# Routing without filler products, gates computed from x2, and the last sums in halves

## What was changed

It makes these edits together:

- The four keep_busy calls of the routing (14, 4, 8 and 12 products of 512 columns) are gone.
- TensorE turns x2 in place of n2. VectorE subtracts mean times the column sums of the gate weights from the products, then multiplies by the inverse deviation and adds the bias. The column sums come from six new products, ahead of the first query and key products of attention.
- ScalarE copies the turned blocks before it computes the root of the same pass.
- VectorE makes the low part of chunk 0 after oh0, and that of chunk 2 after the low parts of the gathered tokens.
- The last sums go by halves of 384 columns in a new order; the product with the first half starts when that half's low part is there; the addition for block 4's other tokens comes after the low parts; ScalarE issues half of the output's stores.

```diff
+FIN_ORDER = ((0, 0), (1, 0), (2, 0), (0, 1), (1, 1), (2, 1), (3, 0), (3, 1), (4, 0), (4, 1))
-NORM_BUSY, GATE_BUSY, RANK_BUSY, CHOICE_BUSY = 14, 4, 8, 12
...
             for c in range(C):
+                if c:
+                    h2_turned(c - 1)
+                if c == C - 1:
+                    h2_turned(c)
                 root_of()
-                if c >= 1:
-                    h2_turned(c - 1)
-            h2_turned(C - 1)
...
+            for c in range(C):
+                a.wait_ge(s_fin, FIN_ORDER.index((c, 1)) + 1)
+                r0, r1 = PARTS[1]
+                a.dma_start(tok(out)[r0:r1, c, :], base[r0:r1, c, :]).then_inc(s_out, 16)
...
+            step(dve.tensor_tensor(shift_, down(mv2[:, :, 0]), across(gbias[:, E:2 * E]), ALU.mult))
             d.wait_ge(s_gate, 1)
...
+            step(dve.tensor_tensor(lg, ps[0:P, 2, 0:C * E].rearrange("p (c e) -> p c e", e=E), shift_, ALU.subtract))
+            step(dve.tensor_tensor(lg, lg, down(rstd2[:, :]), ALU.mult))
+            step(dve.tensor_tensor(lg, lg, across(gbias[:, 0:E]), ALU.add))
...
-            split_lo(0, 0)
             d.wait_ge(s_rank, 1)
...
             d.wait_ge(s_oh0, C)
+            split_lo(0, 0)
...
             split_lo(1, 0)
-            split_lo(2, 0)
             d.wait_ge(s_eh, 1)
...
+            split_lo(2, 0)
...
+            for c in range(C - 1):
+                others_y(c)
             for half in range(2):
                 d.wait_ge(s_yh, half + 1)
...
+            others_y(C - 1)
             d.wait_ge(s_yin, C)
+            for n, (c, half) in enumerate(FIN_ORDER):
+                d.wait_ge(s_sel, n + 1)
+                bv = base[:, c, half * HB:(half + 1) * HB]
+                dve.scalar_tensor_tensor(bv, ps[0:P, LAST_BANK[c] + half, 0:HB], wtok[:, c:c + 1], bv,
...
+            pe.wait_ge(s_wgs, 1)
+            for m in range(DC):
+                ins = mm(ps[0:P, 6, E:2 * E], one[:, :].broadcast_to((128, P)), wgs[:, m, :], start=m == 0, stop=m == DC - 1)
             ins.then_inc(s_gb, 1)
...
-            held = front_w[1][0]
-            keep_busy(NORM_BUSY, held[:, 0:128], held[:, 0:512], 3)
-            turn_n2(C - 1)
+            turn_x2(C - 1)
             gate_products(C - 2)
-            keep_busy(GATE_BUSY, held[:, 0:128], held[:, 0:512], 3)
             gate_products(C - 1).then_inc(s_gate, 1)
-            keep_busy(RANK_BUSY, held[:, 0:128], held[:, 0:512], 3)
...
-            keep_busy(CHOICE_BUSY, held[:, 0:128], held[:, 0:512], 4)
             pe.wait_ge(s_oh0, C)
+            pe.wait_ge(s_n2, C)
...
+            for half in range(2):
+                for c in range(3):
+                    bias_y(c, half)
+                pe.wait_ge(s_yl, half + 1)
+                for c in range(3):
+                    spread_y(c, half).then_inc(s_sel, 1)
+            for c in range(3, C):
                 for half in range(2):
+                    if c == C - 1:
+                        pe.wait_ge(s_fin, FIN_ORDER.index((0, half)) + 1)
                     bias_y(c, half)
+                    spread_y(c, half).then_inc(s_sel, 1)
```

More of the change, by code:

```diff
@@ L135, in build @@
         wgs = sb("wgs", [128, DC, E], F32)
-        gbias = sb("gbias", [P, E], F32)
+        gbias = sb("gbias", [P, 2 * E], F32)
+        one = sb("one", [128, 1], F32)
+        mv2 = sb("mv2", [P, C, 2], F32)
+        rstd2 = sb("rstd2", [P, C], F32)
         bc = [sb(f"bc{i}", [128, D], F32) for i in range(2)]
@@ L148, in build @@
         mv = sb("mv", [P, 2], F32)
-        rstd = sb("rstd", [P, 1], F32)
         var = sb("var", [P, C], F32)
@@ L376, in build @@
             "probs_turned", "probs_hi", "probs_lo", "heads_done", "heads_hi", "heads_lo"))
-        s_wp, s_x2, s_base, s_n2, s_n2T, s_h2T, s_gate = (sem(n) for n in (
-            "attn_projected", "x2_made", "base_made", "n2_made", "n2_turned", "h2T_made", "gates_done"))
+        s_wp, s_x2, s_base, s_n2, s_x2T, s_h2T, s_gate = (sem(n) for n in (
+            "attn_projected", "x2_made", "base_made", "n2_made", "x2_turned", "h2T_made", "gates_done"))
         s_wgs, s_gb, s_gbr = sem("gate_weights_scaled"), sem("gate_bias_done"), sem("gate_bias_read")
@@ L521, in _ @@
             for c in range(C):
-                sp.wait_ge(s_fin, c + 1)
-                for r0, r1 in PARTS:
-                    sp.dma_start(tok(out)[r0:r1, c, :], base[r0:r1, c, :]).then_inc(s_out, 16)
+                sp.wait_ge(s_fin, FIN_ORDER.index((c, 1)) + 1)
+                r0, r1 = PARTS[0]
+                sp.dma_start(tok(out)[r0:r1, c, :], base[r0:r1, c, :]).then_inc(s_out, 16)
             with sp.If(n_over > 0):
@@ L547, in _ @@
             gp.memset(onesb[:, :], 1.0).then_inc(s_const, 1)
+            gp.memset(one[:, :], 1.0).then_inc(s_const, 1)
             step(gp.memset(cmask[:, :], 0.0))
@@ L888, in h2_turned @@
             def h2_turned(c):
-                a.wait_ge(s_n2T, c + 1)
+                a.wait_ge(s_x2T, c + 1)
                 for m0, m1 in ((0, 4), (4, DC)):
@@ L977, in _ @@
             with a.If(n_over > 0):
-                a.wait_ge(s_fin, C)
+                a.wait_ge(s_fin, 2 * C)
                 with a.Fori(0, K_OVER) as s:
@@ L1023, in _, with norm @@
             rsqrts = [0]
-            def norm(out_, in_):
+            def norm(c, out_, in_):
                 dve.bn_stats(stats[:, 0, 0, :], in_[:, 0:HB])
                 step(dve.bn_stats(stats[:, 0, 1, :], in_[:, HB:D]))
-                step(dve.bn_aggr(mv[:, :], stats[:, 0, :, :]))
-                rsqrt(mv[:, 1:2], EPS, ALU.add, rstd[:, :], 1)
-                return dve.tensor_scalar(out_, in_, mv[:, 0:1], rstd[:, :], ALU.subtract, ALU.mult)
+                step(dve.bn_aggr(mv2[:, c, :], stats[:, 0, :, :]))
+                rsqrt(mv2[:, c, 1:2], EPS, ALU.add, rstd2[:, c:c + 1], 1)
+                return dve.tensor_scalar(out_, in_, mv2[:, c, 0:1], rstd2[:, c:c + 1], ALU.subtract, ALU.mult)
             step(dve.memset(ps[:, 4:6, 0:HB], 0.0))
@@ L1075, in _ @@
                     step(last)
-            d.wait_ge(s_const, 8)
+            d.wait_ge(s_const, 9)
             dve.tensor_copy(onesr[:, :], onesb[:, :]).then_inc(s_ones, 1)
@@ L1214, in _ @@
             d.wait_ge(s_gb, 1)
-            dve.tensor_copy(gbias[:, :], ps[0:P, 6, 0:E]).then_inc(s_gbr, 1)
+            dve.tensor_copy(gbias[:, :], ps[0:P, 6, 0:2 * E]).then_inc(s_gbr, 1)
             unit_lo(2)
@@ L1306, in _ @@
                 d.wait_ge(s_x2, c + 1)
-                norm(n2[:, c, :], x2[:, c, :]).then_inc(s_n2, 1)
+                norm(c, n2[:, c, :], x2[:, c, :]).then_inc(s_n2, 1)
+            across = lambda v_: v_.rearrange("p (o e) -> p o e", o=1).broadcast_to((P, C, E))
+            down = lambda v_: v_.rearrange("p (c o) -> p c o", o=1).broadcast_to((P, C, E))
+            shift_ = rt[:, 9, 8:8 + C * E].rearrange("p (c e) -> p c e", e=E)
+            d.wait_ge(s_gbr, 1)
+            step(dve.tensor_tensor(shift_, down(mv2[:, :, 0]), across(gbias[:, E:2 * E]), ALU.mult))
             d.wait_ge(s_gate, 1)
@@ L1315, in _ @@
             ef5 = rt[:, 6, 8:8 + C]
-            d.wait_ge(s_gbr, 1)
-            step(dve.tensor_tensor(lg, ps[0:P, 2, 0:C * E].rearrange("p (c e) -> p c e", e=E),
-                                   gbias[:, :].rearrange("p (o e) -> p o e", o=1).broadcast_to((P, C, E)), ALU.add))
+            step(dve.tensor_tensor(lg, ps[0:P, 2, 0:C * E].rearrange("p (c e) -> p c e", e=E), shift_, ALU.subtract))
+            step(dve.tensor_tensor(lg, lg, down(rstd2[:, :]), ALU.mult))
+            step(dve.tensor_tensor(lg, lg, across(gbias[:, 0:E]), ALU.add))
             for c in range(C):
@@ L1439, in _, with others_y @@
             d.wait_ge(s_base, C)
-            for c in range(C):
+            def others_y(c):
                 d.wait_ge(s_yg[c], 16)
@@ L1455, in _ @@
             with d.If(n_over > 0):
-                d.wait_ge(s_fin, C)
+                d.wait_ge(s_fin, 2 * C)
                 with d.Fori(0, K_OVER) as s:
@@ L1518, in _ @@
                 if i == min(TURN_X):
-                    pe.wait_ge(s_const, 8)
+                    pe.wait_ge(s_const, 9)
                 if i in TURN_X:
@@ L1778, in _, with turn_x2 @@
             pe.wait_ge(s_trl, 2 * STEPS)
-            def turn_n2(c):
-                pe.wait_ge(s_n2, c + 1)
+            def turn_x2(c):
+                pe.wait_ge(s_x2, c + 1)
                 if c:
@@ L1784, in turn_n2 @@
                 for m in range(DC):
-                    ins = nc.tensor.transpose(blocks(0, 128, DC, P)[:, m, :], n2[:, c, m * 128:(m + 1) * 128],
+                    ins = nc.tensor.transpose(blocks(0, 128, DC, P)[:, m, :], x2[:, c, m * 128:(m + 1) * 128],
                                               ident[0:P, 0:P])
-                ins.then_inc(s_n2T, 1)
+                ins.then_inc(s_x2T, 1)
             def gate_products(c):
@@ L1795, in gate_products @@
                 return ins
-            pe.wait_ge(s_wgs, 1)
             for c in range(C):
@@ L1808, in _ @@
```

(16 more changed lines are left out.)

## The program it belongs to

```python
x = x + gnn(layernorm(x))                   # 625 nodes, 768 features, 10000 edges + self-loops
# _L0_ffn_ref(layernorm(x)):
h = _ln(x, ln1_g, ln1_b)                    # 12 heads of 64, causal attention
x = x + attention(h) @ Wp + bp              # this is x2 in the kernel
h2 = _ln(x, ln2_g, ln2_b).reshape(-1, d)
gate_logits = h2 @ Wg                       # 8 experts
w, sel = jax.lax.top_k(gate_logits, 1)
w = jax.nn.softmax(w, axis=-1)              # over one value
hid = relu(einsum('nd,edf->enf', h2, W1) + b1)
y = einsum('enf,efd->end', hid, W2) + b2
return x + einsum('ne,end->nd', combine, y)
```

## Where the time went without the edit

| what | value |
|---|---|
| median of three runs | 882.93 us |
| the profiled execution's own time | 885.82 us |
| its span | 884.2 us |
| TensorE matmul busy | 850.2 us (96%) |
| VectorE busy | 715.1 us (81%) |
| ScalarE busy | 552.2 us (62%) |
| VectorE's final sum: start, length | 879.23 us, 1.02 us |

### Its profile

One profiled execution on the slowest core, in us unless ns is written; L12 is line 12 of the kernel. 1 busy time (PEld: TensorE's weight loads), 2 busy tenths in 40 slices (PEclk: granted clock), 3 DMA queues, 4 the chain that ended last, 5 costly groups with the idle time before them and its releaser, 6 DMA issues.

```text
span 884.2 us, 14643 instructions
## 1 busy us (share of the span) xinstructions
PE 850.2 (96%) x5336; PEld 819.3 (93%) x5336; DVE 715.1 (81%) x1095; ACT 552.2 (62%) x785; POOL 78.2 (9%) x85
## 2 busy tenths in 40 slices
PE   7999999989899998999989999999999999999997
PEld 7889999989789887899979999999999999999996
DVE  6999675873578788665887897998989899898995
ACT  4612342353577777614577787888878788787870
POOL 2000000230400000031600000000000000000040
PEclk9999999999999999999999999999999999999997
DMA  7030008153930033430898999999999999999974
GB/s 218 23 108 1 19 6 174 54 154 75 321 110 2 1 107 103 148 88 1 273 363 309 364 347 375 343 363 372 354 376 359 364 372 357 376 354 372 368 260 130
DMA packets 116232, 196.00 MB, mean 222 GB/s; under 512 B 34052, under 2 KB 83420, under 8 KB 116182
## 3 DMA queue, kind: packets, MB, share of 16 engines
q1 hardware_dynamic: 107988, 169.08, 56.6%
q0 software_dynamic: 6368, 24.19, 8.0%
q10 hardware_dynamic: 1826, 2.06, 0.9%
HBM read 177.40 MB, written 17.90 MB: 221 GB/s over the span
## 4 chain that ended last, share of the span: by engine, by line
PE 56%; DVE 21%; DMA 12%; ACT 5%; issue 5%; SPq 0%; DVEq 0%; ACTq 0%
PE ps L1486 12%; DVE wlo L994 11%; DMA raw<-in_L_ffn_W 11%; PE ps L1900 10%; PE ps L1881 9%; PE ps L1663 7%; PE ps L1739 3%; PE ps L1717 2%; PE ps L1567 2%; PE ps L1593 2%; PE ps L1702 2%; ACT whi L664 2%; PE ps L1515 2%; PE ps L1866 1%; DMA xs<-in_x 1%
## 5 line engine op out<-in xcount | busy, mean ns | idle before, releaser
L994 DVE TENSOR_TENSOR wlo<-raw,whi 128x2304 fp32r<-128x2304 f32 (+1 forms) x150 | 352.8, 2360 | 21.6 <-ACT whi L664 20.9
L664 ACT ACTIVATE whi<-raw 128x2304 fp32r<-128x2304 f32 (+1 forms) x152 | 300.7, 1979 | 82.4 <-DMA raw<-in_L_ffn_W 30.6
L1900 PE MATMUL ps<-whi,hTT 128*128 128x384 f32 x768 | 202.7, 340 | 1.0 <-ACT oh7T L664 1.0
L1900 PEld LDWEIGHTS ps<-whi,hTT 128*128 128x128 f32 x768 | 140.3, 189 | 1.2 <-ACT oh7T L664 1.2
L1881 PE MATMUL ps<-whi,hgh 128*128 128x384 f32 x384 | 133.2, 347 | 1.3 <-DVE hgl L994 1.3
L1900 PE MATMUL ps<-wlo,hTT 128*128 128x384 f32 x384 | 129.7, 338 | 0.0
L1881 PE MATMUL ps<-whi,hgl 128*128 128x384 f32 x384 | 129.1, 336 | 0.0
L1881 PE MATMUL ps<-wlo,hgh 128*128 128x384 f32 x384 | 128.4, 334 | 0.0
L1881 PEld LDWEIGHTS ps<-whi,hgh 128*128 128x128 f32 x384 | 72.2, 188 | 1.5 <-DVE hgl L994 1.5
L1900 PEld LDWEIGHTS ps<-wlo,hTT 128*128 128x128 f32 x384 | 72.8, 190 | 0.0
L1881 PEld LDWEIGHTS ps<-wlo,hgh 128*128 128x128 f32 x384 | 72.3, 188 | 0.0
(11 more groups left out here) (291 smaller groups left out, 1627.6 us busy)
## 6 DMA issues: line engine op xcount, KB each, us to landing
raw<-in_L_ffn_W SPq DMA_DIRECT2D x128, 1152.0 KB, 6.9
hs_d<-bc POOLq DMA_DIRECT2D x13, 384.0 KB, 6.4
raw<-in_L_gnn_W SPq DMA_DIRECT2D x4, 1152.0 KB, 6.3
hs<-hs_d POOLq DMA_DIRECT2D x8, 384.0 KB, 5.5
ys_d<-ysb POOLq DMA_DIRECT2D x7, 384.0 KB, 6.0
raw<-in_L_ffn_Wv SPq DMA_DIRECT2D x6, 384.0 KB, 5.4
raw<-in_L_ffn_Wq SPq DMA_DIRECT2D x12, 192.0 KB, 3.7
raw<-in_L_ffn_Wk SPq DMA_DIRECT2D x12, 192.0 KB, 3.4
```

What stands on the lines that cost most here:

```text
L664: act.activation(out_, in_, func).then_inc(s, 1)
L994: dve.tensor_tensor(out_, in_, hi_, ALU.subtract).then_inc(s, 1)
L1900: ins = mm(ps[0:CAP, 4 + half, 0:HB], l, rr, start=k == 0 and j == 0 and jj == 0, stop=k == FCH - 1 and j == JW - 1 and jj == 2)
```

## On the chip

Slower: a run takes 0.59% more time than it did.

| | before | changed |
|---|---|---|
| median | 882.73 us (7 runs) | 889.51 us (7 runs) |
| lowest to highest | 881.81 to 887.0 | 885.58 to 891.32 |
| profiled execution: time, span | 885.82, 884.2 us | 888.75, 887.2 us |
| mean granted clock of the profiled execution | 0.991 | 0.984 |

The ratio changed to before is 1.0059, 95% interval 1.0038 to 1.0079: slower. Timed again on another chip, the same changed kernel had 1.0037 (1.0012 to 1.0061).

The account below looks back on a forecast made before the run. Bound by a serial routing chain up to the first expert, then by weight transfers and TensorE together; +2.0 - 2.5 - 2.5 = -3.0 us at best, taken as -2.4: 880.5 us, range 877.3 to 883.6.

Parts of the forecast that it names:

- the sums and their wait cost 2.0 us: Ahead of attention: six new products, some 0.7 us waiting for the scaled weights and 1.3 us of products, +2.0 us.
- the sentence on the other side: Clock falls in idle routing and beside the column-sum products, transfers pass nothing on: 884.5 us; no chance of its own given.
- x2 gates and no filler bring the logits to 411 us and the one-hot 3.5 us forward: Routing: last turn about 2 us sooner, logits near 411 and not 413.66, one-hot 3.5 us sooner.
- half clock for the gathering and counting alone: Routing without filler: gathering and counting products probably start at half clock and lose about 1.7 us.
- The two more VectorE operations: Routing: two more small VectorE operations, +0.4.
- the low part of 2.47 us moved behind the one-hot is off the path: Routing: the move takes the 2.47 us off the path to the one-hot, though the path then meets the counting products.
- the first expert begins 2 to 3 us sooner, and 2.5 us are passed on: Routing to experts: first expert 2 to 3 us sooner; weight transfers, still waiting for low parts, pass on about 2.5.
- the end is about 2.5 us shorter: End: last sum halved, 0.5 us less; stores on two queues and first half's products sooner, together about 2 us less.
- The halved last sum: End: the last sum of 1.02 us is halved, 0.5 us less.

## Looking back

### Why the prediction was wrong

I forecast 880.5 us, in a range of 877.3 to 883.6, most likely no change and else faster; the kernel took 889.51 us and is slower, 1.0059 (1.0038 to 1.0079).

**The main cause is the six column-sum products ahead of attention, and the largest part of their price is a fall of TensorE's clock.** In the profiled pair they stretch the time from the first gate-bias product to the first keys from 9.33 to 14.70 us, +5.4 us on TensorE, which sets the pace there. Added alone to the kernel before, they gave the same 14.69 us and a median 3.05 us higher (ratio 1.0024, 0.9999 to 1.0048). With the gates computed from n2 again and no sums, the stage took 9.32 us and the changed kernel was 3.3 us faster in the median (886.28 against 889.61 us on one chip). In a second profiled execution of the changed kernel the stage took 13.13 us, +3.8.

- *Step: the sums and their wait cost 2.0 us.* This term was mis-sized: +5.4 us in one execution, +3.8 in the other. The wait was right, 0.80 us against 0.7, and so were the products at full clock, 1.2 us against 1.3. What I left out of the sum was the clock: 0.3 us into the second group of products of 8 columns the granted clock fell from 1.00 to 0.50, at about 214.4 us, and stayed there until 221.2. The sums took 2.45 us in place of 1.21, and the query and key products 12.68 in place of 10.55: 0.8 + 2.45 + 2.13 = 5.4, of which the clock is 3.4, half of its 6.8 us. With the sums placed between wide products instead, they took 1.21 us, the clock stayed at 1.00, and the stage took 10.66 us. With the wait alone taken away, the clock still fell, from 216.2 to 219.6, and the stage took 12.16 us. So two such groups in a row are enough for the fall here, and the wait is not needed for it. The fall lasted 3.4 us without the wait, but in the three profiled executions with the wait it lasted 6.8, 6.8 and 3.4 us, so that the wait lengthens it is not shown. The fall was named only in the sentence on the other side, with a time of 884.5 us; it belonged in the main sum, at its full size.

- *Step: x2 gates and no filler bring the logits to 411 us and the one-hot 3.5 us forward.* This failed. Counted from the start of block 4's x2, the logits began 9.34 us later in the changed kernel and 9.22 before, the one-hot 15.27 us and 15.40. The turn did start 2 us sooner, 2.9 us after x2 in place of 4.9. But the clock fell to 0.50 right then, at about 412.3, and stayed to 429.4: the turn took 1.48 us (0.8 before), and the last two blocks' gate products together 4.86 (about 2.4 at full clock), 3.1 us lost. With filling products ahead of the last turn, the logits began 6.4 us after x2. I had counted half clock for the gathering and counting alone, at 1.7 us for both. The gathering alone took that, 8.61 in place of 6.96 us, and the 20 counting products took 2.3 us in place of 1.3. The Trainium skill, "TensorE: Matmul & The Clock Gate", section "What's actually happening", puts it so: "the default state is throttled, and activity releases the throttle". The trace agrees in the routing, 0.50 after TensorE's 1 us gap at 411.5 and through the scattered routing products. Ahead of attention the clock fell with TensorE shown busy. The two more VectorE operations took 0.46 us, against 0.4.

- *Step: the low part of 2.47 us moved behind the one-hot is off the path.* Only a small part of it was won. From the logits to the one-hot it took 5.93 us in the changed kernel and 6.18 before, some 0.7 us won with the two added operations set aside. Before, the counting products ran beside the low part; now VectorE waits for them, and at half clock they took 2.3 us.

- *Step: the first expert begins 2 to 3 us sooner, and 2.5 us are passed on.* The first part failed: the first expert began 25.74 us after x2, 24.81 before. The second has no support in the traces. With the sums moved and filler put back, it began after 21.8 us, and x2 to the first bias product of the end took 462.1 us (462.7 and 464.6 in two executions of the changed kernel, 463.7 before). With the filler merely removed it began after 28.2 us, and that same length was 462.8 us. So 6.4 us of difference at the start of the experts became 0.7 us at their end, where the same code spreads by over 3 us (460.0 to 463.7). That speaks against the whole 6.4 being passed on, and leaves open whether a part is. What would take it up is read from the chain, and not shown by a run of its own: the chain there goes over weight transfers of 10.42 us in the kernel before and 11.95 in the changed one, while the DMA share is 1.00 to 1.02 from 442 to 460 us. The first transfer left 19.0 us after x2 in the changed kernel and 14.5 before, since the low part that frees its buffer moved behind the one-hot. I had counted that move as a gain alone.

- *Step: the end is about 2.5 us shorter.* Right in direction. With the end's changes alone the kernel took 882.49 us, 1.55 us less in the median, ratio 0.996 (0.9942 to 0.9978), so the timed gain may be as large as I said. A single trace does not show it: the end took 14.9 and 16.0 us in two executions of the changed kernel and 16.1 before. The halved last sum took 0.62 us where the whole one took 1.02, 0.4 less against 0.5.

What stays open: the traces of the pair explain 3.0 us, and the medians of the first comparison differ by 6.8. On the other chip it was 4.65. Executions of one kernel spread by 5 to 12.5 us in the later comparisons, and rows show parts of that elsewhere (the first gate-bias product began between 209.2 and 213.8 us, and in some traces the clock fell once more between 350 and 363 us, inside attention). The parts alone add to less than the whole, +0.24% (sums), +0.06% (no filler) and -0.4% (end), all with intervals of about 0.2% to either side. One suspect was never tried alone, the moved low parts. The kernel with no filler, the new end and the moved low parts, but no sums, had +0.14%, where no filler and the new end alone add to -0.34%. The difference is about 0.5%, 4 us, by the ratios, and 2.4 us by the medians. Since the three were timed on two chips, this is a hint and no proof that delaying the first weight transfer costs something of its own.

### What to carry to other kernels

A small group of products is cheap only where the clock holds. Here six products of 8 columns cost 1.2 us between wide ones (314 columns), and 4.6 us right behind a like group, with what followed them at half clock counted in. So place such a group between wide products, look at the granted clock of the stretch behind it, and price it with that. Profile more than one execution before a stage is called gained or lost: the same stage of the same kernel took 14.70 and 13.13 us here, and its end 14.9 and 16.0. Before you count a shorter chain as gained, look whether the next stage runs on transfers: 6.4 us at its start came to 0.7 at its end here, with over 3 us of spread. And filler that looks useless may hold the clock for the products behind it (0.50 for at most 3.4 us of the routing with filler, for 14 to 20 us without), so price its removal by every product up to the next wide stage.

### What was not expected of the hardware

The clock fell while TensorE was shown busy. In the changed kernel with the gate weights scaled earlier, so that TensorE did not wait, it had products of 8 columns from 213.97 to 216.66 us with no idle time, and the clock fell from 1.00 to 0.50 at about 216.2. In the kernel before, it fell near 413.6 although filling products had been put around the gate products, and was back at 1.00 by 417. And six such products alone, 1.21 us long and between wide ones, did not bring it down, at 213.5 and at 220.0 us of the kernel with the sums moved between the query and key groups. The length of a fall was not the same in two executions of one kernel, 6.8 and 3.4 us in the same stage of the changed one.
